# A narrower fill behind every GpSimd gather in a graph layer kernel

**Trace summary.** How to read it: one execution, slowest core, us unless ns; L and a number is a source line. 1 busy time by engine, 2 the same in 40 slices (tenths; PEclk the granted TensorE clock), 3 DMA queues, 4 the chain that set the end, 5 groups by cost and what they waited for, 6 DMA issues and landing times. The chain is left out here.

```text
span 3382.3 us, 76670 instructions
## 1 busy us (share of the span) xinstructions
PE 2979.6 (88%) x21350; PEld 2402.1 (71%) x21351; DVE 2641.9 (78%) x4924; ACT 1699.5 (50%) x5754; POOL 2077.2 (61%) x3347
## 2 busy tenths in 40 slices
PE   7995648889898888998988889888859999999999
PEld 4564537777676767776766677676648888888899
DVE  4574548889888888988988889888857777777786
ACT  4651216556555555665655566555543433333343
POOL 2888878888888888888888888888500000000000
PEclk9997769999999999999999999999879999999999
DMA  7567876666666666666666666666331000100000
GB/s 270 182 209 242 304 239 198 183 181 193 194 187 184 184 195 191 187 187 196 193 182 182 202 184 191 183 194 188 98 98 42 20 20 23 37 20 17 17 21 10
DMA packets 285469, 509.70 MB, mean 151 GB/s; under 512 B 84049, under 2 KB 186870, under 8 KB 277508
## 3 DMA queue, kind: packets, MB, share of 16 engines
q0 software_dynamic: 86032, 287.41, 29.8%
q1 hardware_dynamic: 198900, 220.45, 20.6%
q10 hardware_dynamic: 384, 0.00, 0.0%
HBM read 415.38 MB, written 92.29 MB: 150 GB/s over the span
## 5 line engine op out<-in xcount | busy, mean ns | idle before, releaser
L978 POOL DMA_INDIRECT gat<-scratch_table,idx x1376 | 1332.0, 968 | 231.6 <-issue 226.8
L1337 PE MATMUL ps_s<-msg,oh 128*128 128x272 f32 x4000 | 1055.9, 414 | 41.4 <-DVE msg L1183 26.3
L1337 PEld LDWEIGHTS ps_s<-msg,oh 128*128 128x128 f32 x4000 | 758.5, 197 | 198.1 <-ACT tmp L1044 42.1
L1053 ACT ACTIVATE acc<-acc,sc 128x33 f32<-128x33 f32 x2000 | 458.8, 339 | 230.4 <-DVE acc L1171 230.4
L1580 POOL DMA_DIRECT2D out<-y x13 | 9.8, 756 | 899.6 <-DVE y L1794 899.6
L1183 DVE TENSOR_TENSOR msg<-gat,ps_m 128x2048 f32<-128x2048 f32 x250 | 559.2, 2276 | 0.0
L1627 ACT ACTIVATE h<-ps_h,fsh,fsc 128x512 f32<-128x512 f32 (+1 forms) x416 | 290.8, 750 | 508.9 <-PE ps_h L1840 508.9
L1044 ACT ACTIVATE tmp<-ps_s,sc 128x33 f32<-128x33 f32 x2000 | 384.4, 304 | 17.2
L140 POOL MEMSET rest_e<- 128x192 f32 x1376 | 388.3, 282 | 0.7
L1033 ACT CAST oh<-ps_o 128x1024 f32<-128x1024 bf16 x250 | 259.1, 1037 | 143.4 <-PE ps_o L1277 122.4
L1670 DVE CAST h_hi<-h 128x1024 fp32r<-128x1024 f32 (+1 forms) x208 | 137.2, 660 | 201.7 <-ACT h L1627 201.5
(11 more groups left out here) (217 smaller groups left out, 5406.1 us busy)
## 6 DMA issues: line engine op xcount, KB each, us to landing
d16r<-scratch_dst SPq DMA_DIRECT2D x250, 256.0 KB
scratch_ahead<-stage SPq DMA_DIRECT2D x30, 1152.0 KB, 4.8
gat<-scratch_ahead POOLq DMA_DIRECT2D x30, 1152.0 KB
scratch_acc<-acc SPq DMA_DIRECT2D x250, 136.0 KB
gat<-scratch_table,idx POOLq DMA_INDIRECT x1376
edge<-in_edge SPq DMA_DIRECT2D x250, 88.0 KB
scratch_table<-trow POOLq DMA_DIRECT2D x49, 144.0 KB, 4.1
xin<-in_x SPq DMA_DIRECT2D x49, 128.0 KB, 4.4
```

Of the source, the lines that this page charges most:

```text
L978: pool.indirect_dma_start(out=gat[:, s, c, :], out_offset=None, in_=scr["table_rows"], in_offset=bass.IndirectOffsetOnAxis(ap=idx[:, g * C ...
L1053: act.mul(acc[:, new, cols], acc[:, old, cols], sc[:, j, 0, h:h + 1]).then_inc(scaled, 1)
L1337: last = pe.matmul(ps_s[j][:, 0:SUMS], oh[:, s, j, c, :], msg[:, 2 * (s % 2) + j, c, :], start=(c == 0), stop=(c == C - 1), skip_group_che ...
```

**Timings so far.**

| what | us |
|---|---|
| time, median of 2 runs (3389.61 to 3389.95) | 3389.78 |
| the profiled execution's own time | 3383.94 |
| its span | 3382.3 |
| GpSimd busy in the span | 2077.2 (61%) |
| of 1000 to 1400 us (edge stage): busy GpSimd / TensorE / VectorE | 353.5 / 357.9 / 346.3 |
| node stage, gathers from / to | 96.7 / 443.5 |
| edge stage, gathers from / to | 454.2 / 2417.2 |
| DMA share, 320 to 380 us / 1000 to 1400 us | 0.93 / 0.65 |

**Computes.**

```python
xn = layernorm(x)
feat = xn @ W_n                                   # 6250 x 256, 8 heads of 32
e = leaky(el[src] * mask + er[dst] * mask + em_e) # logits, 8 per edge
a = softmax of e over the edges of one dst
rst = segment_sum(feat[src] * a, dst)             # the gathered rows are feat[src], with el
x = x + rst + linear_attention(xn)
x = x + experts(layernorm(x))
```

**Patch.** The private tile that GpSimd fills behind each gather has 16 columns instead of 192, in both stages. Number and place of the fills, their semaphore waits and the gathers stay.

```diff
 RESTS = 1
-REST_WIDTH = 192
+REST_WIDTH = 16
```

**Predicted.** The prediction took GpSimd's gathers and fills to set the pace of both stages, with VectorE the edge stage's next limit. It summed 95 + 24 + 6 = 125 us, 3390 - 125 = 3265 us, 8 times in 10 between 3225 and 3500.

**After the run.** Faster: a run takes 6.1% less time than it did.

The changed kernel takes 3184.3 us (median of 2 runs, 3183.7 to 3184.91) against 3389.78 us before: a ratio of 0.939, 95% interval 0.937 to 0.942. It is 205 us faster.

What follows compares the result with a forecast made beforehand.

Steps and rivals of the forecast that it cites:

- GpSimd sets the pace, and VectorE takes over as the limit: Both stages: GpSimd paces them, 1.41 us a period in the edge stage, where VectorE becomes the limit after the change.
- A period loses 0.17 us: Each gather-and-fill period on GpSimd: a 16-column fill takes about 110 ns, saving 0.17 us, 234 us over 1376 gathers.
- TensorE and, behind it, VectorE wait 108.1 us in all, so at most that comes back; 95 counted: Edge stage: waits for gathered rows cap the gain at 108.1 us; 95 counted because the first gathers stay exposed.
- The node stage gives 24 + 6 = 30 us: Node stage: 144 gathers ahead of the first reload of x give 24 us; the other 96, at most 16, counted 6.
- The other side: Both stages: gathers grow 0.25 us, periods 0.08, adding some 130 us, about 3520 us; slower by over 2% had chance 0.40.
- the pause: The fill's time behind each gather on GpSimd, which may hide gather cost such as descriptors not yet taken up.
- The range, 3225 to 3500 us: Whole kernel: time expected between these bounds 8 times in 10, around a forecast of 3265 us.
- the cap of 108.1 us: Edge stage: TensorE's and, behind it, VectorE's wait for gathered rows, taken as the most that could come back.

**Why the prediction was right in direction and too small.**

The main cause: the edge stage lasted as long as GpSimd's own work, and the fill was part of it 1376 times. A shorter fill took 172.9 us off that stage, until VectorE's work set its length; another 25.8 us came from the node stage. With the narrow fill in the edge stage alone the kernel took 3213.4 us instead of 3390.8; with it in the node stage alone, 3363.25.

- *GpSimd sets the pace, and VectorE takes over as the limit.* Right. GpSimd's gathers ran from 454 to 2416 us with 4.8 us of other waits than issue gaps. After, VectorE is busy 378 of 400 us. Taking the fill away altogether changes nothing between VectorE's first and last backward scan (1782.7 against 1782.3 us), while GpSimd's waits for VectorE grow from 8.1 to 30.5 us.
- *A period loses 0.17 us.* Too much. A fill of 16 columns takes 130 ns at the median, not 110, and the issue gap grew from 0.16 to 0.18 us, so the usual period went from 1.39 to 1.26 us. That made no difference, but only just: 1376 times 0.13 us is 179 us, and 172.9 were to be had before the edge stage met VectorE's limit.
- *TensorE and, behind it, VectorE wait 108.1 us in all, so at most that comes back; 95 counted.* This is the step that failed: 172.9 us came back. The 108.1 us are TensorE's waits, and VectorE, which becomes the limit, waited longer: 174.1 us for TensorE's matmuls before and 6.4 after, 167.7 less. The wait of TensorE is only the part of a stall in which it had nothing at all. One step of before lost 10.6 us, with 6.95 us of such wait; the rest passed while VectorE waited for TensorE's matmuls at a granted clock of 0.50 (4.90 us for ten instead of 2.56). The runs between show the same: with 104 columns TensorE's waits fell by 60.5 us, VectorE's by 92.2 and the stage by 100.0; with a fill on 16 partitions it was 28.9, 42.1 and 46.9. A second sum needs no waits at all: GpSimd's run of 1962 us against VectorE's 124 steps of 14.38, 1783 us, a difference of 179 before the ends of the stage are counted. Both the step of 14.38 us and VectorE's 174.1 us could be read from the trace of before.
- *The node stage gives 24 + 6 = 30 us.* About right: 25.8 us in the trace, 28 us with that part alone. The path was the one named: VectorE's waits for the reloads of x fell from 84.0 to 55.9 us. The split into 24 and 6 was not measured.
- *The other side: a gather needs the pause and grows by 0.25 us.* It did not happen. A gather takes 969 ns behind the narrow fill and 955 with none, against 968. Something is hidden behind the fill, but it is smaller and shows between the gathers: with no fill the gap is 0.30 us instead of 0.16. Slower had been given a chance of 0.40, for want of a gather without a fill in the trace; nothing in the trace spoke for it.
- *The range, 3225 to 3500 us*, missed the 3184 us on the fast side. Its low end was the cap of 108.1 us with little added, and its wide upper end paid for the pause.

The Trainium skill, Perfetto Trace Analysis, section Identifying the Most-Contended Engine, takes the highest occupancy as the sign of the bottleneck, but judges TensorE by its weight loads and its rate of arithmetic and not by its matmul time. It also takes occupancy as a fair measure of how near GpSimd is to its limit. In the trace of before, from 1000 to 1400 us, the first points at the right engine, by little: GpSimd is busy 353.5 us, VectorE 346.3 and TensorE's weight loads 281.2, while its matmul time, 357.9, would have put TensorE first. The second was not so here: GpSimd was at its limit with 88% busy. Its other 46 us were issue gaps of 0.16 us between its instructions, and it was the one that never waited for another.

That the lower clock was a cost of its own was not tested, and the trace speaks against it: GpSimd, which did not wait, would have brought the rows no sooner had TensorE been faster. The clock is part of why 1 us of TensorE's wait stood for 1.6 us of delay, not of why there was a delay.

**What to carry to other kernels.**

When an engine waits for nothing but its issue gaps through a whole stage, compare its sum, gaps included, with the next engine's undisturbed step times the number of steps. The difference is the most that a relief can bring. If waits are used instead, take those of the engine that becomes the limit, here VectorE's 168 of 173 us, and not those of an engine between the two, here TensorE's 106. Before shortening an instruction on such an engine, see how long the gap is that stays without it: the last 0.12 us of this fill were hidden in one. And an instruction more can cost more than its own time, if the sequencer's work then no longer runs under another instruction.

**What the runs showed of the hardware.**

- Two indirect DMAs in a row on GpSimd leave 0.30 us between them; with a fill in between, the gap behind the fill is 0.16 to 0.18 us. So a fill of 0.12 us lengthens the period by only 0.01 us, from 1.25 to 1.26.
- The fill takes 272 ns at the median for 128 x 192, 199 for 128 x 104, 130 for 128 x 16, and 248 for 16 x 192. An eighth of the partitions saves 9% of the time. This agrees with the Trainium skill, GPSIMD Engine Reference, section Architecture, by which each core of GpSimd owns 16 partitions, so that the other cores' share runs beside it.
- Two fills of 16 columns behind every gather brought issue gaps of 0.6 and 1.2 us, 320 us in all, in the edge stage and nearly none in the node stage. They stand where the sequencer reports a landing or reads a number for the next group. With one fill that read ended under a gather in 195 of 195 cases, with two in none. That the second fill's semaphore wait holds it back is the likely reason and was not tested alone.
